# Thirteen warm-up matmuls on a constant's zeros without a wait, and four input loads divided anew between two queues

## The chip, the cores and the metric

The kernel runs on one Trainium2 chip, the same program on each of its 8 cores, each with its own batch element. The metric is the device time of the slowest core, in microseconds. Nothing passes between the cores, so a gain on seven cores is worth nothing if the eighth stays as it is.

## What is computed

For each batch element (512 tokens, 128 channels) the reference normalises the tokens, and adds to them an attention block (layer norm, 16 heads of 8 channels, projection) and a gated feed-forward block that mixes each token with the one before it:

```
x = L0_attn_z
xn = _layernorm(x, axis=-1)
x = x + _L0_attn_ref(xn, ln_w, ln_b, W_qkv, b_qkv, W_proj, b_proj) + _L0_ffn_ref(xn, W_r, W_k, W_v, mu_r, mu_k)
...
    zn = (z - mu) / jnp.sqrt(var + 1e-05) * ln_w + ln_b
    qkv = (zn @ W_qkv + b_qkv).reshape(b, n, 3, H, DH)
    scores = jnp.einsum('bhqd,bhkd->bhqk', q, k) * scale
    attn = jax.nn.softmax(scores, axis=-1)
    msa = jnp.einsum('bhqk,bhkd->bhqd', attn, v)
    return z + msa_cat @ W_proj + b_proj
```

## The kernel before

The order of every engine's work is written out by hand; engines meet at semaphores. The 512 tokens are four tiles of 128, in two halves of two tiles. The stretch that the change touches is the first ten microseconds.

Loads: SyncE (SP) issues the first half of z (L285), the weights of q and k (L286, 128 KB), the other five weights (L287, 320 KB) and two rows of constants (L288). ScalarE (ACT) issues the second half of z (L343) and the column constants (L345), and then waits for the weights of q and k to scale them into `w_first` (L348).

VectorE (DVE) first sets `warm`, a 128x128 tile of zeros (L673). It then waits for z's first half, takes its statistics (L678, L681, L683), waits for the second half and takes those. GpSimd (POOL) turns each half's variance into 1/sqrt (L314). DVE then writes the four normalised tiles `zn` (L608), in its queue behind the statistics of both halves.

TensorE (PE) waits for `warm` (L509) and runs ten warm-up matmuls on it (L504), whose result nobody reads. Each is an fp32 128x128x128 product and shows as two passes in the trace. Then it waits for the identity and turns the four tiles of `zn` (L516); its queue is in order, so the turning can't begin ahead of the end of the warm-ups. ACT writes the turned halves as `zn_T` (L352). PE multiplies them by `w_first` (L458: q of half 0, k of half 0, q of half 1), and ACT and DVE make the stacked q and k of it (`q_hi` L358, `k_hi` L622, `q_pair` L614, `k_pair` L626, `q_st` and `k_st` L633). From there DVE, PE and ACT go through 32 steps of scores, exp and products with v (L434, L381, L452), then the output.

The constant 0.0 of the language (`const_aps`) is a 128x1 tile that POOL sets in the program's preamble, ahead of the barrier behind which the kernel's blocks start.

Of the kernel before, what the change touches and what calls it, by code (L numbers as in the profile page):

```python
# [13 lines left out]
P = 128  # L14
# [3 lines left out]
NT = T // P  # L18
# [8 lines left out]
PAIR = 2  # L27
# [13 lines left out]
EXP_SCALE = SCALE / GROW ** 2  # L41
SHIFT = 60.0
DEN_MIN, DEN_MAX = 1e-27, 1e28
WARM_UP = 10
FIRST = 2 * PAIRS

# [3 lines left out]
W_Q, W_K, W_V, W_PROJ, W_R, W_FK, W_FV = range(7)  # L51
# [10 lines left out]
def build(nc, z, w_all, cols, rows, out):  # L62
    with ExitStack() as ctx:
        def sb(name, shape, dt=F32):
            return ctx.enter_context(nc.sbuf_tensor(name, shape, dt))

        def sem(name):
            return ctx.enter_context(nc.semaphore(name))

        z_sb = sb("z_sb", [P, NT, D])
        w_sb = sb("w_sb", [P, 7, D])
# [4 lines left out]
        row_sb = sb("row_sb", [P, 2, D])  # L77

        ident = sb("ident", [P, P])
        warm = sb("warm", [P, P])  # L80
        ones = sb("ones", [P, 1])
        minus_half = sb("minus_half", [P, NT])
        one_minus_mu = sb("one_minus_mu", [P, 2])
# [55 lines left out]
        bank = ctx.enter_context(nc.psum_tensor("bank", [P, 8, T], F32))  # L139
        S, J, O = 0, 4, 6  # L140
# [11 lines left out]
        s_z = [sem(f"z_half{i}_loaded") for i in range(2)]  # L152
        s_w_qk = sem("w_q_and_w_k_loaded")
# [7 lines left out]
        s_bias = sem("bias_of_q_and_mu_steps_done")  # L161
        s_w_first = sem("weights_of_first_pair_done")
        s_w_second = sem("weights_of_second_pair_done")
        s_warm_in = sem("operand_of_warm_up_set")

        s_bn = sem("bn_stats_done")
        s_mv = sem("mean_var_done")
# [65 lines left out]
        def half(i):  # L233
            return slice(i * HT, (i + 1) * HT)

        def tile(t):
            return slice(t * P, (t + 1) * P)

        def tiles_of(i):
            return slice(i * HTILES, (i + 1) * HTILES)  # L240
# [10 lines left out]
        def step_done(s):  # L251

            return s + 1 + FIRST - PAIRS
# [6 lines left out]
        def first_weights(x):  # L260

            return (w_first[:, x, :].rearrange("p (j r c) -> p j r c", j=GH, r=PARTS),
                    w_sb[:, (W_Q, W_K)[x], :].rearrange("p (j pr c) -> p j pr c", j=GH, pr=NPG)[:, :, 0, :].unsqueeze(2)
                    .to_broadcast([P, GH, PARTS, PAIR_G * DH]))
# [6 lines left out]
        def again_if_needed(eng):  # L272
            eng.wait_ge(s_redo, 1)
            again = eng.alloc_register("again")
            eng.reg_load(again, redo[0:1, 0:1])
            return again
# [4 lines left out]
        @block.sync  # L281
        def _(sp):
            z_tok = z.rearrange("(p t) d -> p t d", t=NT)
            out_tok = out.rearrange("(p t) d -> p t d", t=NT)
            sp.dma_start(z_sb[:, tiles_of(0), :], z_tok[:, tiles_of(0), :]).then_inc(s_z[0], 16)  # L285
            sp.dma_start(w_sb[:, 0:W_V, :], w_all[:, 0:W_V, :]).then_inc(s_w_qk, 16)  # L286
            sp.dma_start(w_sb[:, W_V:, :], w_all[:, W_V:, :]).then_inc(s_w, 16)  # L287
            sp.dma_start(row_sb[:, :, :], rows.partition_broadcast(P)).then_inc(s_rows, 16)  # L288
            for i in range(2):
                sp.wait_ge(s_y, (1, len(Y_PARTS))[i])  # L290
                sp.dma_start(out_tok[:, tiles_of(i), :], y_sb[:, tiles_of(i), :]).then_inc(s_store, 16)
            again = again_if_needed(sp)
            sp.wait_ge(s_store, 32)
            with sp.If_ne(again, 0):
                sp.wait_ge(s_x_y, 1)
                sp.dma_start(out_tok, y_sb[:, :, :]).then_inc(s_store, 16)
                sp.wait_ge(s_store, 48)
# [42 lines left out]

        @block.scalar
        def _(act):
            act.dma_start(z_sb[:, tiles_of(1), :], z.rearrange("(p t) d -> p t d", t=NT)[:, tiles_of(1), :])\  # L343
                .then_inc(s_z[1], 16)
            act.dma_start(col_sb[:, :], cols).then_inc(s_cols, 16)  # L345
            act.wait_ge(s_w_qk, 16)
            for x in range(2):
                nc.scalar.activation(*first_weights(x), ACT.Copy, scale=GROW).then_inc(s_w_first, 1)  # L348
            act.wait_ge(s_cols, 16)
            def zn_turned(i):  # L350
                act.wait_ge(s_zn_ps, i + 1)
                nc.scalar.activation(zn_T[:, half(i)], bank[:, ZN_BANK[i], 0:HT], ACT.Identity, scale=ln_w, bias=ln_b)\  # L352
                    .then_inc(s_zn_T, 1)

            def q_high(i):

                act.wait_ge(s_q_ps, i + 1)
                nc.scalar.activation(q_hi[:, half(i)], bank[:, Q0[i], 0:HT], ACT.Identity, scale=low,  # L358
                                     bias=b_q_low[:, 0:1]).then_inc(s_q_hi0, 1)

            for i in range(2):
                zn_turned(i)
            act.wait_ge(s_bias, 2)
            for i in range(2):
                q_high(i)

            for n in range(FIRST):
                i, pair = divmod(n, PAIRS)
                first = step_banks(pair)[0]
                act.wait_ge(s_scores, n + 1)  # L370
                nc.scalar.activation(probs[:, 0, PAIR * pair:PAIR * (pair + 1), half(i)],  # L371
                                     bank[:, first:first + PAIR, half(i)], ACT.Exp, scale=EXP_SCALE, bias=-SHIFT)\
                    .then_inc(s_probs, 1)
            for s in range(PAIRS, STEPS - PAIRS):
                u, pair = divmod(s, PAIRS)
                heads = slice(PAIR * pair, PAIR * (pair + 1))
                first = step_banks(s)[0]
                if u >= SLOTS:
                    act.wait_ge(s_pv, pv_done(u - SLOTS))
                act.wait_ge(s_scores, step_done(s))  # L380
                nc.scalar.activation(probs[:, u % SLOTS, heads, :], bank[:, first:first + PAIR, :], ACT.Exp,  # L381
                                     scale=EXP_SCALE, bias=-SHIFT).then_inc(s_probs, 1)
                if s == GATE_STEP:
                    act.wait_ge(s_r_ps, 1)
                    nc.scalar.activation(gate[:, :], bank[:, JOB_BANK["ffn_r"], :], ACT.Tanh, scale=0.5)\
                        .then_inc(s_gate, 1)
            u = UNITS - 1
            act.wait_ge(s_pv, pv_done(u - SLOTS))
            act.wait_ge(s_scores, step_done(STEPS - 1))
            for i in range(2):  # L390
                nc.scalar.activation(  # L391
                    probs[:, u % SLOTS, :, half(i)], bank[:, J - PAIR:J + PAIR, half(i)], ACT.Exp, scale=EXP_SCALE,
                    bias=-SHIFT).then_inc(s_probs, 1)

            again = again_if_needed(act)
            with act.If_ne(again, 0):
                for e in range(H):
                    act.wait_ge(s_x_max, 2 * e + 2)
                    for qt in range(NT):
                        nc.scalar.activation(probs[:, 0, qt, :], bank[:, S + qt, :], ACT.Exp, scale=SCALE,  # L400
                                             bias=x_bias[:, qt:qt + 1], accum_out=x_den[:, qt:qt + 1])\
                            .then_inc(s_x_probs, 1)
# [3 lines left out]
        def _(pe):  # L406
# [93 lines left out]
                        mm.then_inc(s_v_ffn, 1)  # L500

            def warm_up(times):
                for i in range(times):
                    mm = nc.tensor.matmul(bank[:, S + PAIR + i % PAIR, 0:P], warm[:, :], warm[:, :], start=True, stop=True)  # L504
                return mm

            skips_exact = pe.mark_branch_hint_location()
            pe.wait_ge(s_warm_in, 1)  # L509
            warm_up(WARM_UP)  # L510
            pe.wait_ge(s_ident, 2)

# [52 lines left out]
            with nc.body("pe_exact", valid_engines=[mybir.EngineType.PE]):  # L565
                pe.wait_ge(s_y, len(Y_PARTS))
                for e in range(H):
                    g, j = divmod(e, GH)
                    if j == 0:
                        for x, w in enumerate((W_Q, W_K)):  # L570
                            for i in range(GH):
                                at = GH * DH * i + DH * g
                                mm = nc.tensor.matmul(bank[CW * i:CW * i + DH, J + x, :], w_sb[:, w, at:at + DH], zn_T[:, :],
                                                      start=True, stop=True)
# [5 lines left out]
                    for qt in range(NT):  # L580
                        mm = nc.tensor.matmul(bank[:, S + qt, :], x_q[rows_of, tile(qt)], x_k[rows_of, :], start=True,
                                              stop=True)
                    mm.then_inc(s_x_scores, 1)
                    pe.wait_ge(s_x_probs, NT * (e + 1))
                    for qt in range(NT):
                        for kt in range(NT):
                            mm = nc.tensor.transpose(bank[:, O, tile(kt)], probs[:, 0, qt, tile(kt)], ident[:, :])
                        mm.then_inc(s_x_turned, 1)
                        pe.wait_ge(s_x_copied, NT * e + qt + 1)
                        for kt in range(NT):  # L590
                            mm = nc.tensor.matmul(bank[:, O + 1, qt * DH:(qt + 1) * DH], x_probs_T[:, tile(kt)],
                                                  v_sb[:, kt, e, 0:DH], start=kt == 0, stop=kt == NT - 1)
                        mm.then_inc(s_x_pv, 1)
                pe.wait_ge(s_x_heads, H)
                for t in range(NT):
                    mm = nc.tensor.transpose(bank[:, J, tile(t)], x_msa[:, t, :], ident[:, :])
# [8 lines left out]
        def _(dve):  # L605
# [57 lines left out]
            def heads_normed(g, n, blocks):  # L663
# [5 lines left out]
                nc.vector.tensor_tensor(msa[:, blocks, DH * g:DH * (g + 1)], o_T[:, g % 2, blocks, 0:DH],  # L669
                                        rden.unsqueeze(2).to_broadcast([P, blocks.stop - blocks.start, DH]), ALU.mult)\  # L670
                    .then_inc(s_msa, 1)

            nc.vector.memset(warm[:, :], 0.0).then_inc(s_warm_in, 1)  # L673

            for i in range(2):
                dve.wait_ge(s_z[i], 16)
# [178 lines left out]
```

## Time and profile before

| | us |
|---|---|
| median of 3 runs (lowest, highest) | 53.37 (53.35, 53.52) |
| the profiled execution's own time | 53.62 |
| its span, first to last instruction, slowest core | 51.8 |
| spans of the 8 cores | 50.0 to 51.8 |
| busy on the slowest core: PE, ACT, DVE, POOL | 43.8, 35.6, 28.5, 9.6 |

A row of the timeline reads: start in us, duration in us, engine, line, operation, tile written <- tiles read, shapes, and the count of the instructions merged into it; in brackets how long the engine was idle ahead of it and what released it. "PE" is the matmul itself, "PEld" the load of its weights, which overlaps.
### The profile page before, as it was taken

To read this page: it belongs to the slowest core of one execution; us is meant where nothing else is said; L and a number is where in the kernel's file an instruction comes from. 1 tells how busy PE (TensorE), PEld (TensorE's weight loads), DVE (VectorE), ACT (ScalarE), POOL (GpSimd) and SP (SyncE) were. 2 spreads that over 40 slices of the span, in tenths; PEclk is the share of its full clock that TensorE was granted. 3 is DMA by queue.
4 is the path that set the end of the run, shared out by engine and by line. 5 is a ranking of instruction groups with operands and counts; after the bars stand their busy time and mean duration, and the time that the engine had idled before them with its cause. 6 is when DMAs were issued, how large, how long until landed. Compare 5 with 4: busy or idle time off the path is not lost.

```text
span 51.8 us, 861 instructions; the slowest of 8 cores (50.0 to 51.8 us)
## 1 busy us (share of the span) xinstructions
PE 43.8 (85%) x306; PEld 19.7 (38%) x306; DVE 28.5 (55%) x92; ACT 35.6 (69%) x42; POOL 9.6 (18%) x21
## 2 busy tenths in 40 slices
PE   1999589998999878999859999997999889873910
PEld 1999248773422012142041313415151322411600
DVE  1009840299999999898993005900019800059860
ACT  0723053449797999997997789599998999950000
POOL 4951996000004950000000000800000000000000
PEclk9999999999999999999999999999999999999997
DMA  0497200000000000000000000000000000000032
GB/s 0 91 274 190 77 30 0 0 0 0 0 0 6 0 0 13 0 0 0 0 0 0 0 0 0 0 0 0 0 13 6 0 0 0 0 0 0 0 125 77
DMA packets 1156, 1.17 MB, mean 23 GB/s; under 512 B 256, under 2 KB 1024, under 8 KB 1152
## 3 DMA queue, kind: packets, MB, share of 16 engines
q1 hardware_dynamic: 864, 0.98, 7.2%
q10 hardware_dynamic: 288, 0.14, 1.2%
q8 instruction: 2, 0.03, 0.2%
q14 instruction: 2, 0.02, 0.1%
HBM read 0.86 MB, written 0.26 MB: 22 GB/s over the span
## 4 chain that ended last, share of the span: by engine, by line
DVE 40%; PE 24%; ACT 17%; issue 7%; DMA 6%; POOL 1%; DVEq 0%; ACTq 0%; POOLq 0%
ACT probs L381 16%; PE bank L452 9%; DMA z_sb<-z 6%; DVE rows_qk L639 5%; PE bank L458 4%; PE bank L462 4%; PE bank L434 3%; DVE mixed L739 3%; DVE q_st L652 3%; PE bank L491 2%; DVE k_st L655 2%; DVE q_hi L649 2%; DVE k_hi L622 2%; DVE k_st L633 2%; DVE xn L608 2%
## 5 line engine op out<-in xcount | busy, mean ns | idle before, releaser
L381 ACT ACTIVATE probs<-bank 128x1024 f32<-128x1024 f32 x28 | 27.0, 1026 | 2.3 <-PE bank L434 1.9
L452 PE MATMUL bank<-probs,v_sb 128*32 128x512 f32 (+1 forms) x160 | 17.2, 517 | 0.5 <-ACT probs L391 0.3
L434 PE MATMUL bank<-q_st,k_st 32*128 32x512 f16 x60 | 10.6, 385 | 1.2 <-ACT probs L381 1.0
L434 PEld LDWEIGHTS bank<-q_st,k_st 32*128 32x128 f16 x60 | 2.6, 91 | 14.8 <-ACT probs L381 9.3
L452 PEld LDWEIGHTS bank<-probs,v_sb 128*32 128x32 f32 x160 | 3.5, 108 | 5.4 <-issue 2.7
L504 PE MATMUL bank<-warm 128*128 128x128 f32 x20 | 4.6, 429 | 1.0 <-DVE warm L673 1.0
L504 PEld LDWEIGHTS bank<-warm 128*128 128x128 f32 x20 | 4.3, 331 | 1.0 <-DVE warm L673 1.0
L458 PE MATMUL bank<-zn_T,w_first 128*128 128x256 f32 x8 | 3.5, 584 | 0.2 <-ACT zn_T L352 0.2
L338 POOL TENSOR_TENSOR k_act<-k_relu 128x512 f32<-128x512 f32 x1 | 1.0, 1041 | 13.6 <-DVE k_relu L743 13.6
L748 DVE SCALAR_TENSOR_TENSOR ffn<-gate,bank 128x512 f32<-128x512 f32 x1 | 0.7, 687 | 5.0 <-PE bank L462 5.0
L758 DVE STREAM_TRANSPOSE o_T<-bank 128x256 f32<-128x256 f32 x2 | 0.9, 450 | 4.6 <-PE bank L452 4.6
L743 DVE TENSOR_SCALAR k_relu<-bank 128x512 f32<-128x512 f32 x1 | 0.7, 692 | 4.1 <-PE bank L491 4.1
L622 DVE TENSOR_SCALAR k_hi<-bank,col_sb 128x128 f16<-128x128 f32 (+1 forms) x3 | 1.2, 390 | 2.9 <-PE bank L458 2.9
L333 POOL TENSOR_TENSOR y_part<-z_sb,xn 128x512 f32<-128x512 f32 x1 | 1.3, 1283 | 7.7 <-DVE xn L608 7.7
L639 DVE STREAM_SHUFFLE rows_qk<-bank 128x512 int32<-128x512 int32 x4 | 2.7, 732 | 0.0
L678 DVE BATCH_NORM_STATS2 bn<-z_sb 128x6 f32<-128x128 f32 x4 | 1.0, 282 | 3.0 <-DMA z_sb<-z 3.0
L352 ACT ACTIVATE zn_T<-bank,col_sb 128x256 f32<-128x256 f32 x2 | 1.1, 564 | 2.1 <-PE bank L516 2.1
L371 ACT ACTIVATE probs<-bank 128x512 f32<-128x512 f32 x4 | 2.1, 594 | 0.6 <-PE bank L417 0.6
L458 PEld LDWEIGHTS bank<-zn_T,w_first 128*128 128x128 f32 x8 | 2.1, 292 | 0.9 <-issue 0.4
L348 ACT ACT_TABLE_LOAD x1 | 1.3, 1283 | 1.6 <-PEq L848 1.6
L358 ACT ACTIVATE q_hi<-bank,b_q_low,col_sb 128x256 f16<-128x256 f32 x2 | 1.1, 564 | 1.8 <-PE bank L458 1.8
L462 PE MATMUL bank<-w_sb,msa_T 128*128 128x128 f32 x8 | 1.4, 300 | 1.0 <-DVE msa_T L763 0.9
(71 smaller groups left out, 52.1 us busy)
## 6 DMA issues: line engine op xcount, KB each, us to landing
w_sb<-w_all SPq DMA_DIRECT2D x1, 320.0 KB, 4.8
out<-y_sb SPq DMA_DIRECT2D x2, 128.0 KB, 1.7
z_sb<-z ACTq DMA_DIRECT2D x1, 128.0 KB, 3.4
z_sb<-z SPq DMA_DIRECT2D x1, 128.0 KB, 3.2
w_sb<-w_all SPq DMA_DIRECT2D x1, 128.0 KB, 3.3
row_sb<-rows SPq DMA_DIRECT2D x1, 128.0 KB, 5.6
col_sb<-cols ACTq DMA_DIRECT2D x1, 5.5 KB, 3.4
```

Source lines behind the costliest of these rows:

```text
L333: nc.gpsimd.tensor_tensor(y_part[:, :, :], z_sb[:, :, :], xn[:, :, :], ALU.add).then_inc(s_base, 1)
L371: nc.scalar.activation(probs[:, 0, PAIR * pair:PAIR * (pair + 1), half(i)], bank[:, first:first + PAIR, half(i)], ACT.Exp, scale=EXP_SCALE ...
L381: nc.scalar.activation(probs[:, u % SLOTS, heads, :], bank[:, first:first + PAIR, :], ACT.Exp, scale=EXP_SCALE, bias=-SHIFT).then_inc(s_pr ...
L434: mm = nc.tensor.matmul(bank[:, at, :], k_st[own, g, tile(kt)], q_st[own, g, :], start=True, stop=True)
L452: mm = nc.tensor.matmul(bank[CW * j:CW * (j + 1), at, 0:tokens.stop - tokens.start], v_sb[:, kt, GH * g + j, :], probs[:, u % SLOTS, j, to ...
L458: return nc.tensor.matmul(bank[:, at, to], w, zn_T[:, half(i)], start=True, stop=True)
L462: mm = nc.tensor.matmul(bank[:, at, tile(to0 + n)], of[:, tile(t)], w, start=True, stop=True)
L504: mm = nc.tensor.matmul(bank[:, S + PAIR + i % PAIR, 0:P], warm[:, :], warm[:, :], start=True, stop=True)
L622: nc.vector.tensor_scalar(k_hi[:, a:b], k_keys(a, b), low, None, ALU.mult).then_inc(s_k_hi, 1)
L639: nc.vector.stream_shuffle(rows_qk[:, g2, x, :].bitcast(I32), bank[:, JOB_BANK["qk"], :].bitcast(I32), rows_from).then_inc(s_qk_rows, 1)
L652: nc.vector.scalar_tensor_tensor(q_st[:, g, :], q_rows, bias, q_hi[:, :], ALU.add, ALU.subtract)\
L739: nc.vector.scalar_tensor_tensor(mixed[:, i, :], xn_T[:, P:P + T], col_sb[:, C_MU + i:C_MU + i + 1], mix_t[:, i, :], ALU.mult, ALU.add).th ...
```

## The change

Ten warm-up matmuls become thirteen. They read the preamble's zeros, so the tile `warm`, its memset on DVE and PE's wait for it go. SP now issues both halves of z, one behind the other, and then the 320 KB of weights and the rows; ACT issues the column constants and then the weights of q and k.

```
-WARM_UP = 10
+WARM_UP = 13
...
-        warm = sb("warm", [P, P])
...
-            sp.dma_start(z_sb[:, tiles_of(0), :], z_tok[:, tiles_of(0), :]).then_inc(s_z[0], 16)
-            sp.dma_start(w_sb[:, 0:W_V, :], w_all[:, 0:W_V, :]).then_inc(s_w_qk, 16)
+            for i in range(2):
+                sp.dma_start(z_sb[:, tiles_of(i), :], z_tok[:, tiles_of(i), :]).then_inc(s_z[i], 16)
...
-            act.dma_start(z_sb[:, tiles_of(1), :], z.rearrange("(p t) d -> p t d", t=NT)[:, tiles_of(1), :])\
-                .then_inc(s_z[1], 16)
             act.dma_start(col_sb[:, :], cols).then_inc(s_cols, 16)
+            act.dma_start(w_sb[:, 0:W_V, :], w_all[:, 0:W_V, :]).then_inc(s_w_qk, 16)
...
             def warm_up(times):
+                zeros = nc.const_aps.tensor(0.0, [P, P])
                 for i in range(times):
-                    mm = nc.tensor.matmul(bank[:, S + PAIR + i % PAIR, 0:P], warm[:, :], warm[:, :], start=True, stop=True)
-                return mm
+                    nc.tensor.matmul(bank[:, S + PAIR + i % PAIR, 0:P], zeros, zeros, start=True, stop=True)
...
-            pe.wait_ge(s_warm_in, 1)
...
-            nc.vector.memset(warm[:, :], 0.0).then_inc(s_warm_in, 1)
```

## Rows read from the trace of the kernel before

**Rows 1.** The view of the cores: span and mean granted clock of each.
```profile
core 0: 51.8 us, clock 0.995
core 1: 50.7 us, clock 1.000
core 2: 51.8 us, clock 0.967
...
core 4: 51.7 us, clock 0.967
...
core 6: 50.5 us, clock 0.994
core 7: 50.0 us, clock 1.000
```

**Rows 2.** The chain that ended last, core 0: start us, us, what.
```profile
0.73 3.22 DMA z_sb<-z
...
5.83 0.36 DVE zn L608
```

**Rows 3.** The timeline of core 0, all engines but PE.
```profile
0.24 0.10 POOL L848 MEMSET const-float32-0.0<- 128x1 f32 x1 [0.24 <-issue]
...
0.82 0.17 DVE L673 MEMSET warm<- 128x128 f32 x1 [0.82 <-PEq L848]
...
4.46 0.51 ACT L348 ACTIVATE w_first<-w_sb 128x128 f32<-128x128 f32 x2 [1.53 <-DMA w_sb<-w_all]
...
4.79 0.48 DVE L678 BATCH_NORM_STATS2 bn<-z_sb 128x6 f32<-128x128 f32 x2
```

**Rows 4.** The timeline of core 0, PE alone.
```profile
1.04 4.64 PE L504 MATMUL bank<-warm 128*128 128x128 f32 x20 [1.04 <-DVE warm L673]
6.32 1.31 PE L516 MATMUL bank<-ident,zn 128*128 128x128 f32 x4 [0.64 <-DVE zn L608]
7.80 2.79 PE L458 MATMUL bank<-zn_T,w_first 128*128 128x256 f32 x6 [0.16 <-ACT zn_T L352]
10.42 1.05 PE L462 MATMUL bank<-w_sb,zn_T 128*128 128x128 f32 x8
```

**Rows 5.** The timeline of core 1, DVE and PE.
```profile
5.82 1.32 DVE L608 TENSOR_SCALAR zn<-z_sb,mean_var,rstd 128x128 f32<-128x128 f32 x4
...
6.32 1.21 PE L516 MATMUL bank<-ident,zn 128*128 128x128 f32 x4 [0.64 <-DVE zn L608]
7.62 1.53 PE L458 MATMUL bank<-zn_T,w_first 128*128 128x256 f32 x6
```

**Rows 6.** The timeline of core 2, PE.
```profile
1.04 3.93 PE L504 MATMUL bank<-warm 128*128 128x128 f32 x20 [1.04 <-DVE warm L673]
6.23 1.21 PE L516 MATMUL bank<-ident,zn 128*128 128x128 f32 x4 [1.25 <-DVE zn L608]
7.53 2.90 PE L458 MATMUL bank<-zn_T,w_first 128*128 128x256 f32 x6
```

**Rows 7.** The windows of core 2, half a microsecond each.
```profile
4.00:4.50 0.50, 0.50 (x6) 0.50 (x6) 0.50 (x4) 0.03 (x1) 0.00 (x0) 1.00 1.30 282
...
7.50:8.00 0.50, 0.47 (x1) 0.50 (x2) 0.00 (x0) 0.50 (x1) 0.50 (x1) 0.50 0.09 14
```

**Rows 8.** The timeline of core 3, PE.
```profile
1.04 4.18 PE L504 MATMUL bank<-warm 128*128 128x128 f32 x20 [1.04 <-DVE warm L673]
6.02 1.17 PE L516 MATMUL bank<-ident,zn 128*128 128x128 f32 x4 [0.80 <-DVE zn L608]
```

**Rows 9.** The timeline of core 4, DVE and PE.
```profile
5.63 1.28 DVE L608 TENSOR_SCALAR zn<-z_sb,mean_var,rstd 128x128 f32<-128x128 f32 x4
...
6.12 1.17 PE L516 MATMUL bank<-ident,zn 128*128 128x128 f32 x4 [1.11 <-DVE zn L608]
```

**Rows 10.** The timeline of core 6, ACT and DVE.
```profile
4.63 0.51 ACT L348 ACTIVATE w_first<-w_sb 128x128 f32<-128x128 f32 x2 [1.70 <-DMA w_sb<-w_all]
4.64 0.48 DVE L678 BATCH_NORM_STATS2 bn<-z_sb 128x6 f32<-128x128 f32 x2
...
5.65 1.32 DVE L608 TENSOR_SCALAR zn<-z_sb,mean_var,rstd 128x128 f32<-128x128 f32 x4
```

More of the change, by code:

```diff
@@ L163, in build @@
         s_w_second = sem("weights_of_second_pair_done")
-        s_warm_in = sem("operand_of_warm_up_set")
         s_bn = sem("bn_stats_done")
```

## The prediction, made before the change was run

> **What bounds the kernel now.** I read the view of the cores first, because the metric is the slowest of eight. The spans fall into two groups [rows 1]: cores 0, 2 and 4 at 51.7 to 51.8 us, the others (1, 6 and 7 are shown) at 50.0 to 50.7. So the question is less what bounds a core than what sets three of them apart. The mean clock gives a first hint: 0.967 on cores 2 and 4. The chain of waits of core 0 begins with the landing of z and leads through the statistics to `zn` at 5.83 [rows 2], so the beginning lies on the path, and what is behind it follows at its distance.
>
> Then the timelines, side by side. Cores 0 and 1 write `zn` at 5.83 and 5.82 [rows 2, 5], and on both PE begins to turn it at 6.32. But the six passes of L458 take 2.79 us on core 0 and 1.53 us on core 1 [rows 4, 5], and the spans differ by 1.1 us [rows 1]. A second pair says the same: cores 4 and 6 write `zn` at 5.63 and 5.65 [rows 9, 10] and end at 51.7 and 50.5. **TensorE at its lower clock in the projections costs 1.1 to 1.2 us on the path**, and nothing behind gives it back. I use 1.15.
>
> Two ways lead there. On core 2 the pace rises near 4.1 us: it starts six passes in the half microsecond from 4.0 [rows 7], where the slow pace (20 passes in 4.64 us, 0.232 us each [rows 4]) makes two. So its warm-ups end at 4.97, PE idles 1.25 us, turns `zn` in 1.21 us, and from 7.5 the granted clock is 0.50 (1.2 GHz) [rows 6, 7]; L458 takes 2.90 us. Core 4 is of this kind, with 1.11 us of idleness [rows 9]. Core 3 idled 0.80 us [rows 8] and isn't among the slow ones. On core 0 the pace never rises in the warm-ups: they run to 5.68, PE idles 0.64 us, and turning and projections still go at the slow pace [rows 4]. Core 1 has the same warm-ups and the same gap and is faster in L516 already (1.21 against 1.31 us [rows 4, 5]). The same program, and the clock rises at another moment on each core; with eight cores one is nearly always among the losers.
>
> **The change, part by part.**
>
> *The wait and the memset.* DVE's memset runs from 0.82 to 0.99 and PE starts at 1.04 [rows 3, 4]. The zeros that PE will read are set at 0.24 to 0.34, ahead of the barrier. No row shows when PE itself is through the barrier; the bounds are a little ahead of 0.82 and the old 1.04. I take 0.82, the start of the nearest engine: 0.22 us earlier. On DVE the memset lay in the wait for z (to 3.95 [rows 2]) and is worth nothing.
>
> *Three more warm-ups*, six passes. At the slow pace 6 x 0.232 = 1.39 us; at the fast one 0.13 us each (eight passes of L462 in 1.05 us [rows 4]), 0.79 us. That one zero column, read again and again, loads as quickly as a full tile no row shows; the nearest row is the same shape's 0.232 us, which I take, and 10% either way would be 0.6 us of a whole slow warm-up at most. The new end of the warm-ups:
> - Core 2's kind: 4.97 - 0.22 + 0.79 = 5.54 (0.1 less, as one more pass is done before the rise). `zn` lets PE start at 6.23 [rows 6]; the idle stretch falls from 1.25 to 0.7 to 0.8 us, as on core 3.
> - Core 3's kind: 5.22 - 0.22 + 0.79 = 5.79, idle 0.23 us.
> - Core 0's kind: 0.82 + 26 x 0.232 = 6.85. No gap at all is left ahead of `zn`, ready for PE at 6.32 [rows 4], and the clock should be up by about then, as it was on core 1 in spite of a gap.
>
> So cores 0, 2 and 4 each gain 1.15 us. **What it costs:** the turning is queued behind the warm-ups, ACT's `zn_T` behind the turning, and the chain behind that. A half is turned once its second tile is, and that tile is written 0.33 us after the first (a quarter of 1.32 [rows 5]); so what moves is only what the warm-ups overrun 6.32 + 0.33 = 6.65, less the one pass (0.13) that stands ahead of it: 6.52. On core 0 that is 6.85 - 6.52 = 0.33, of which some 0.05 is the drain of the last pass: 0.28 us. On core 1, where the clock rises ahead of 6.32, about 0.1. Cores that get z early (core 7, span 50.0) pay up to half a microsecond, which the slowest doesn't see.
>
> *The loads.* The first half of z keeps its place (issued 0.73, landed 3.95 [rows 2]) and has the small columns beside it instead of the second half. Gain 0 to 0.3 us. The second half takes the slot of the weights of q and k, which were there at 4.46 [rows 3]. DVE takes the second half at 4.79 [rows 3]: 0.33 us of cover on core 0. On core 6 the slot's landing starts ACT at 4.63 and DVE takes the half at 4.64 [rows 10]: no cover. If the first half comes earlier the second becomes the gate, since `zn` stands behind both halves' statistics in DVE's queue (from 4.79 to 5.83, 1.04 us). So `zn` moves by -0.3 to +0.2 us. I take 0: on core 0's kind the warm-ups' end is the gate and hides a gain. The weights of q and k go second on ACT's queue, in the place of the columns, at about the same time as before. Even half a microsecond later than 4.46 they are scaled (0.51 us) by 5.5, and PE wants them at 7.62 at the earliest [rows 5]: 2 us of cover, and behind it each us is a us. The columns go ahead of them and come sooner. The 320 KB stay third on SP behind as many bytes. ACT issues two transfers and SP four, as before, so the table load and the rows keep their places: nothing.
>
> **The sum**, on the profiled execution (53.62 us: the span of 51.8 and 1.8 around it). Core 0: 51.8 - 1.15 + 0.28 = 50.93. Core 1: 50.7 + 0.1 = 50.8. Core 2: 51.8 - 1.15 = 50.65. The slowest is 50.93, 0.87 less than 51.8: 52.75. The median of the runs is 0.25 us under the profiled one; the saving carries over: 53.37 - 0.87 = **52.5 us**. The ends: PE starting at 1.04 adds 0.2; z's landings and another mix of the cores' phases are worth -0.4 to +0.3. The forecast's own range is 52.1 to 52.85.
>
> **The rivals.**
> 1. *The clock still falls or stays low on one core*, 12%. For it: core 2 lost it although PE was turning tiles from 6.23 to 7.44, so the turning doesn't seem to hold it; and a core whose clock rises still earlier than at 4.1 would idle about 0.9 us, between the 0.80 after which core 3 was fast and the 1.11 after which core 4 wasn't. Against: on the eight cores here no gap over 0.8 us would be left. One core is enough: it ends near 51.7 as before, and the time is 53.3 to 53.4. That the change doesn't do what it says is this case too.
> The Trainium skill (TensorE: Matmul & The Clock Gate, Part 4: PE-mode transpose) says that matmuls in transpose mode don't count as PE activity for the clock in the way of others. Core 2's fall behind 1.21 us of turning agrees [rows 6, 7]; by that rule alone I would give this rival 20%, with the same 53.3 to 53.4.
> 2. *Slower: the tail of the warm-ups without the clock*, 7%. If one core's clock stays low behind thirteen warm-ups as core 0's did behind ten, it has the slow projections and the overrun: 51.8 + 0.33, so 53.7. It decides from where the warm-ups end behind 6.52 with the clock still low. For it: core 0 went at the slow pace through L458, though PE had been busy 4.64 us of the 5.28 ahead of the turning. Against: there is no gap in the new stretch.
> 3. *z's second half comes late*, 0.4 us or more behind its cover, and `zn` with it, 8%: the clock's gain stays, 52.8 to 53.1. For it core 6's missing cover; against, the slot carries the same bytes as before.
> 4. *Nothing overruns and z comes earlier*, 6%: no core has its rise late, the first half lands 0.3 us sooner: 50.5 us of span, 52.0 to 52.1.
>
> **How the numbers follow.** The forecast has 67%. The range 52.05 to 53.05 holds it, nearly all of rival 3 and most of rival 4, and leaves out rivals 1 and 2, 2 in 10. A measurement of this kernel tells 0.3% (0.16 us) from no change. Faster: 67, 8, 6 and the lower edge of rival 1, 82%; within: the rest of rival 1, 10%; slower: rival 2 and a rest, 8%.
>
> **What would show it.** PE's first L504 near 0.8 with 26 passes; no granted clock of 0.50 behind 7 us and L458's six passes near 1.53 us on all eight cores; the spans within 1 us of each other where it was 1.8; on cores of core 0's kind L516 starting right behind the warm-ups; DVE's second pair of statistics following the first without a wait. I am wrong if a core keeps L458 near 2.8 us, if warm-ups end behind 6.9 us, or if DVE waits for z's second half by over 0.3 us.

## The result, and the profile after

| | before | after |
|---|---|---|
| median, us (lowest to highest) | 53.45 (53.35 to 53.55), 4 runs | 52.81 (52.68 to 52.90), 4 runs |
| ratio, 95% interval | | 0.9879 [0.9847, 0.9911] |
| the profiled execution's own time | 53.62 | 52.77 |
| spans of the 8 cores | 50.0 to 51.8 | 49.7 to 50.9 |

The kernel is 0.64 us (1.2%) faster; 52.5 was forecast, within 52.05 to 53.05, and a saving of 0.87. The interval above and the one ratio given further on leave out executions over 1.5% above a kernel's quickest, as slow ones; with ten warm-ups that would leave out most executions of the kernel before on the other chips, so the medians of the experiments are over all executions. The view of the cores of the changed kernel, to be held against [rows 1]:

```profile
core 0: 50.4 us, clock 0.983
core 1: 50.2 us, clock 0.994
core 2: 50.5 us, clock 0.997
...
core 4: 50.8 us, clock 1.000
...
core 6: 50.9 us, clock 0.996
core 7: 49.7 us, clock 0.989
```

The upper group is gone: no core is beyond 50.9. The mean clock says little by itself, as a core's clock also falls at the very end, when PE has nothing left to do. The timeline of the slowest core, 6, DVE, ACT and PE, shows the beginning (line numbers are lower by 2 to 6 than in the kernel before):

```profile
0.96 5.62 PE L502 MATMUL bank<-const-float32-0.0 128*128 128x128 f32 x26 [0.96 <-PEq L842]
3.50 0.49 DVE L672 BATCH_NORM_STATS2 bn<-z_sb 128x6 f32<-128x128 f32 x2 [3.50 <-DMA z_sb<-z]
...
5.19 0.49 DVE L672 BATCH_NORM_STATS2 bn<-z_sb 128x6 f32<-128x128 f32 x2 [0.78 <-DMA z_sb<-z]
5.35 0.51 ACT L345 ACTIVATE w_first<-w_sb 128x128 f32<-128x128 f32 x2 [2.43 <-DMA w_sb<-w_all]
...
6.07 0.60 DVE L604 TENSOR_SCALAR zn<-z_sb,mean_var,rstd 128x128 f32<-128x128 f32 x2
...
6.56 0.50 PE L512 MATMUL bank<-ident,zn 128*128 128x128 f32 x2
...
7.87 1.53 PE L455 MATMUL bank<-zn_T,w_first 128*128 128x256 f32 x6
```

The last row is the gain: six passes of the projections in 1.53 us, where cores 0 and 2 needed 2.79 and 2.90 [rows 4, 6]. All eight cores show 1.53. The second and third rows are what was given back. z's first half is there at 3.50, sooner than core 0's 3.95 [rows 2], but the second only at 5.19, and DVE stands 0.78 us for it. So `zn` starts at 6.07, later than on any core before (5.83 [rows 2]), and with it everything behind. The chain of waits of that core names the same transfer:

```profile
0.72 0.38 SPq L284
1.16 4.01 DMA z_sb<-z
5.19 0.49 DVE bn L672 x2
```

The warm-ups end at 6.58 here, just when the first tile is ready, and cost nothing on this core.

### The profile page after: what moved, and what is told of

It reads as the page before. It is cut to its first block, busy times and chain, and to the rows that moved or that the text cites. A ratio compares the mean times of both kernels' runs of the same rounds, so it can differ in the third digit from the quotient of the medians.

```text
span 50.9 us, 872 instructions; the slowest of 8 cores (49.7 to 50.9 us)
## 1 busy us (share of the span) xinstructions
PE 43.2 (85%) x312; PEld 19.6 (39%) x312; DVE 28.3 (56%) x91; ACT 35.6 (70%) x42; POOL 9.7 (19%) x21
## 4 chain that ended last, share of the span: by engine, by line
DVE 41%; PE 22%; ACT 17%; DMA 8%; issue 6%; POOL 2%; SPq 1%; DVEq 0%; ACTq 0%
ACT probs L378 16%; PE bank L449 9%; DMA z_sb<-z 8%; DVE rows_qk L635 5%; PE bank L459 4%; PE bank L431 3%; DVE mixed L733 3%; DVE q_st L648 3%; PE bank L488 2%; DVE k_st L651 2%; DVE q_hi L645 2%; PE bank L455 2%; DVE k_hi L618 2%; DVE k_st L629 2%; DVE xn L604 2%
## 5 line engine op out<-in xcount | busy, mean ns | idle before, releaser
L502 PE MATMUL bank<-const-float32-0.0 128*128 128x128 f32 x26 | 5.6, 412 | 1.0 <-PEq L842 1.0
L502 PEld LDWEIGHTS bank<-const-float32-0.0 128*128 128x128 f32 x26 | 5.4, 323 | 1.0 <-issue 1.0
L455 PE MATMUL bank<-zn_T,w_first 128*128 128x256 f32 x8 | 2.2, 401 | 0.0
L345 ACT ACTIVATE w_first<-w_sb 128x128 f32<-128x128 f32 x2 | 0.5, 301 | 2.4 <-DMA w_sb<-w_all 2.4
L655 DVE STREAM_TRANSPOSE o_T<-bank 128x512 f32<-128x512 f32 x3 | 2.1, 707 | 0.0
```

The source lines that it names most:

```text
L455: return nc.tensor.matmul(bank[:, at, to], w, zn_T[:, half(i)], start=True, stop=True)
L502: nc.tensor.matmul(bank[:, S + PAIR + i % PAIR, 0:P], zeros, zeros, start=True, stop=True)
L655: nc.vector.transpose(o_T[:, g % 2, :, :].rearrange("p b c -> p (b c)"), bank[:, O + g % 2, :])\
```

## The experiments

They ran on three further chips, four kernels on each, the kernel before beside them. There the kernel before varied more than in the first four runs: on the second chip from 52.40 to 55.20 us in 23 executions. In only four of those 23 (52.40, 52.41, 52.48, 52.56) did no core reach a span of 51.4. I call a core of 51.4 us or more "slow core"; before, 30 of 184 were. The bound alone doesn't tell why a core is slow: a lost clock, a late z and an overrun of the warm-ups all lengthen a span. A mean clock of 0.96 to 0.97 marks a core whose clock rose and fell again, as on cores 2 and 4 [rows 1]. A mean clock near 1.00 marks nothing: core 0 ran its projections at the slow pace and has 0.995 [rows 1, 4].

| warm-ups | wait | loads | chip | median, us (range) | executions | slow cores |
|---|---|---|---|---|---|---|
| 10 (before) | yes | old | 2 | 53.80 (52.40 to 55.20) | 23 | 30 of 184 |
| 13 (after) | no | new | 2 | 52.89 (52.56 to 55.97) | 10 | 5 of 80 |
| 13 | no | old | 2 | 52.89 (52.77 to 52.98) | 6 | 0 of 48 |
| 10 | yes | new | 2 | 54.14 (53.76 to 55.11) | 6 | 19 of 48 |
| 13, weights held | no | new | 2 | 52.85 (52.59 to 53.43) | 12 | 1 of 96 |
| 10 (before) | yes | old | 3 | 54.04 (52.53 to 55.03) | 11 | 22 of 88 |
| 10 | no | old | 3 | 53.76 (53.53 to 54.97) | 7 | 18 of 56 |
| 11 | no | old | 3 | 53.36 (52.30 to 54.32) | 8 | 7 of 64 |
| 12 | no | old | 3 | 52.66 (52.52 to 53.21) | 6 | 1 of 48 |
| 16 | no | old | 3 | 53.47 (53.34 to 53.52) | 6 | 16 of 48 |
| 10 (before) | yes | old | 4 | 53.65 (52.54 to 55.34) | 11 | 21 of 88 |
| 13 (after) | no | new | 4 | 52.85 (52.62 to 53.15) | 6 | 0 of 48 |
| 12 | no | old | 4 | 53.04 (52.49 to 53.25) | 6 | 1 of 48 |
| 12 | no | new | 4 | 54.41 (52.74 to 54.72) | 6 | 4 of 48 |
| 13 | yes | old | 4 | 53.05 (52.82 to 53.27) | 6 | 1 of 48 |

### The change again, and its two halves apart

My theory after the first profile (A): the clock's gain is whole, and z's second half gave part of it back. The rival (B): the loads are harmless, and the overrun of the warm-ups took it.

The changed kernel itself:

> The changed kernel itself, to stand on the same chip beside the next three. Both theories: 52.7 to 52.9 us against 53.4 for the kernel before, ratio 0.986 to 0.990.

Measured 52.89. Four of its five slow cores are in one execution of 55.97 us, in which one whole die ran at mean clocks of 0.83 to 0.89; nothing is read from them. The fifth is a single core at 52.8 us with clock 0.967, in an execution of 54.72: even thirteen warm-ups left one core out, once in the 20 executions on three chips. The changed kernel's eight quickest executions beside the four quickest of the kernel before give a ratio of 1.0079 [1.0027, 1.0131]: when no core is slow, the old kernel is the quicker one. The change buys its median with that.

The warm-ups alone, the loads as before:

```
-            for i in range(2):
-                sp.dma_start(z_sb[:, tiles_of(i), :], z_tok[:, tiles_of(i), :]).then_inc(s_z[i], 16)
+            sp.dma_start(z_sb[:, tiles_of(0), :], z_tok[:, tiles_of(0), :]).then_inc(s_z[0], 16)
+            sp.dma_start(w_sb[:, 0:W_V, :], w_all[:, 0:W_V, :]).then_inc(s_w_qk, 16)
...
+            act.dma_start(z_sb[:, tiles_of(1), :], z.rearrange("(p t) d -> p t d", t=NT)[:, tiles_of(1), :])\
+                .then_inc(s_z[1], 16)
             act.dma_start(col_sb[:, :], cols).then_inc(s_cols, 16)
-            act.dma_start(w_sb[:, 0:W_V, :], w_all[:, 0:W_V, :]).then_inc(s_w_qk, 16)
```

> The changed kernel's thirteen warm-ups on the preamble's zeros without a wait, with the four loads divided as in the kernel before. Theory A (the clock's gain is whole on every core, and what is missing of it was given back by z's second half, which lands late on SP's queue): 52.3 to 52.6, that is 0.2 to 0.5 us under the changed kernel; DVE takes the second half without a wait on all cores, L458's six passes stay at 1.53 us. Theory B (the loads are harmless and the warm-ups' overrun took the rest): 52.7 to 52.9, as the changed kernel.

Measured 52.89, the changed kernel's own median: theory A's gain of 0.2 to 0.5 us is refuted. The slowest core, 6, of this kernel's timeline tells why:

```profile
0.96 5.91 PE L503 MATMUL bank<-const-float32-0.0 128*128 128x128 f32 x26 [0.96 <-PEq L843]
...
4.93 0.48 DVE L673 BATCH_NORM_STATS2 bn<-z_sb 128x6 f32<-128x128 f32 x2
...
5.94 1.32 DVE L605 TENSOR_SCALAR zn<-z_sb,mean_var,rstd 128x128 f32<-128x128 f32 x4
6.66 0.98 PE L513 MATMUL bank<-ident,zn 128*128 128x128 f32 x4
...
7.94 1.53 PE L456 MATMUL bank<-zn_T,w_first 128*128 128x256 f32 x6 [0.29 <-ACT zn_T L350]
```

DVE waits for nothing, but here the clock rose late, the warm-ups end at 6.87 and PE turns from 6.66 instead of 6.44 (0.5 behind `zn`, as on core 1 before [rows 5]). The projections start at 7.94; without the overrun they stand 1.80 us behind `zn` (7.62 less 5.82 [rows 5]), at 7.74. So the overrun costs 0.20 us on this core, and B holds for it. Two causes reach nearly the same height, z's second half on one core and a late clock on another, and taking away the first leaves the other.

The loads alone, with ten warm-ups, the memset and the wait:

> The changed kernel's loads alone, with the ten warm-ups on the memset tile and its wait. Theory A: some cores keep the slow projections (six passes near 2.8 us) and z's second half comes later, 53.4 to 53.8, ratio 1.000 to 1.008. Theory B: as before, 53.3 to 53.5. A third, that the loads' division brings part of the gain because z's first half lands sooner: 53.0 to 53.2.

Measured 54.14, in the direction of theory A and beyond its 53.8. The third reading, that the loads gain by themselves, is out. 19 of 48 cores are slow, against 30 of 184. The timelines of cores 1 and 2, DVE and PE, and then a pair of rows from core 0:

```profile
1.04 4.01 PE L503 MATMUL bank<-warm 128*128 128x128 f32 x20 [1.04 <-DVE warm L672]
...
6.07 0.49 PE L515 MATMUL bank<-ident,zn 128*128 128x128 f32 x2 [1.02 <-DVE zn L607]
...
7.38 2.64 PE L457 MATMUL bank<-zn_T,w_first 128*128 128x256 f32 x6
...
5.60 0.49 DVE L677 BATCH_NORM_STATS2 bn<-z_sb 128x6 f32<-128x128 f32 x2 [1.26 <-DMA z_sb<-z]
...
8.45 2.59 PE L457 MATMUL bank<-zn_T,w_first 128*128 128x256 f32 x6
...
6.48 0.51 ACT L347 ACTIVATE w_first<-w_sb 128x128 f32<-128x128 f32 x2 [3.56 <-DMA w_sb<-w_all]
...
7.59 1.53 PE L457 MATMUL bank<-zn_T,w_first 128*128 128x256 f32 x6 [0.50 <-ACT zn_T L351]
```

Core 1 is the old loss of the clock, behind 1.02 us of idleness. Core 2, whose warm-ups had run at the slow pace to their end, adds 1.26 us of waiting for z's second half. Core 0 shows a cost that I had excluded: the weights of q and k are there only at 6.48, and ACT scales them ahead of its `zn_T` in its queue, so a cover that I put at 2 us was used up and the projections start at 7.59 where `zn` at 5.29 would have let them at 7.09.

Are the second half's neighbours to blame? The changed kernel, with SP waiting for z's second half ahead of the 320 KB:

```
+            sp.wait_ge(s_z[1], 16)
             sp.dma_start(w_sb[:, W_V:, :], w_all[:, W_V:, :]).then_inc(s_w, 16)
```

> The changed kernel with SP holding the 320 KB of weights and the rows until z's second half has landed. If the second half is late because the weights behind it and beside it take the DMA engines' time (A1): it lands about 0.3 to 0.6 us sooner, DVE no longer waits for it, 52.4 to 52.6. If it is late just because it is issued second (A2): nothing changes at the second half, 52.7 to 52.9. If the 320 KB then come too late for v's product (issued near 4.5, landing near 7.5 to 8.5, wanted near 8.7): up to 0.3 us are lost on some cores.

Measured 52.85: the time is the one of A2. Cores 2 and 4 of its timeline, DVE and PE:

```profile
5.29 0.49 DVE L673 BATCH_NORM_STATS2 bn<-z_sb 128x6 f32<-128x128 f32 x2 [1.23 <-DMA z_sb<-z]
...
4.82 0.60 DVE L605 TENSOR_SCALAR zn<-z_sb,mean_var,rstd 128x128 f32<-128x128 f32 x2
...
8.10 1.53 PE L456 MATMUL bank<-zn_T,w_first 128*128 128x256 f32 x6 [0.59 <-ACT zn_T L350]
```

The second half still came at 5.29 on core 2, with the 320 KB not yet issued, so these are not what holds it back there, and core 5 is like it (5.24). On both the weights of q and k came late too (5.43 and 5.45, at most 4.29 on the others); whether these 128 KB, which ACT issues at the same time, hold z back was not tried. But on the other six cores DVE took the second half at 3.93 to 4.09; in the changed kernel's three profiles only 6 of 24 cores had it that early. One profile can't settle it, but A1 may hold on most cores. The time can't tell A1 from A2 here, because on five of the eight cores the warm-ups ended at 6.58 to 6.87. Core 4 had its `zn` at 4.82, the earliest of the eight, and began the projections at 8.10 because its warm-ups ran to 6.87: 1.5 us of early z were worth nothing.

### The number of warm-ups

To separate the start without a wait from the number, and to find the price on both sides, I varied the number alone, with the old loads.

> Ten warm-ups on the preamble's zeros without a wait, loads as in the kernel before: only the earlier start is new (0.96 instead of 1.04), so the warm-ups end 0.08 us sooner. If it is the number of warm-ups that keeps the clock (theory C), some core is still caught with the slow projections in most executions: median 53.4 to 53.9, as the kernel before, cores at 51.5 to 52.3 in about one case of six. If it is the missing wait (rival), no core is caught: 52.4 to 52.6.

Ten: 53.76, and 18 of 56 cores slow. Leaving out the wait doesn't keep the clock. Core 7 of its timeline, PE:

```profile
0.96 3.93 PE L503 MATMUL bank<-const-float32-0.0 128*128 128x128 f32 x20 [0.96 <-PEq L843]
...
6.02 1.21 PE L513 MATMUL bank<-ident,zn 128*128 128x128 f32 x4 [1.12 <-DVE zn L605]
...
7.32 2.80 PE L456 MATMUL bank<-zn_T,w_first 128*128 128x256 f32 x6
```

This core's clock rose and fell again. Core 2 of the same profile (span 53.2 us, mean clock 1.000) is of another kind, and dearer:

```profile
0.96 4.62 PE L503 MATMUL bank<-const-float32-0.0 128*128 128x128 f32 x20 [0.96 <-PEq L843]
...
8.09 2.90 PE L456 MATMUL bank<-zn_T,w_first 128*128 128x256 f32 x6
10.79 1.91 PE L460 MATMUL bank<-w_sb,zn_T 128*128 128x128 f32 x8
```

All twenty passes of its warm-ups ran at the slow pace, and so did the projections and the eight passes behind them (1.91 us; 1.05 on core 0 before [rows 4], where the clock was up by then). With ten warm-ups, over these experiments, 64 of the 110 slow cores have a mean clock of 0.96 to 0.97, and 46 one of 0.99 to 1.00, ten of them at 53.0 us or more. Four of the 46 lie in traces, and on all four, as on core 0 before [rows 4], the warm-ups were slow to their last pass. With eleven, and with twelve on the new loads, all 11 slow cores have 0.96 to 0.97. So more passes seem to do two things: one more leaves no core of the second kind, and two or three more close the gap in which the first kind loses its clock.

> Eleven warm-ups without a wait, old loads. Warm-ups end by 0.96 + 22 x 0.229 = 6.0 on the latest core, ahead of most cores' need for PE (5.6 to 6.4), so no overrun is left. Theory C with a cover that is nearly enough: most executions without a caught core at 52.4 to 52.6, a few at 53.3 to 53.9; median 52.5 to 52.7. If eleven don't hold the clock, as ten: 53.4 to 53.9. If the overrun costs nothing (rival), it is no better than thirteen: 52.9.

Eleven: 53.36, but no execution is near it. Four lie at 52.30 to 52.73, four at 53.98 to 54.32, and only the latter hold slow cores, each with a mean clock of 0.963 to 0.967: 52.30 is the quickest of any execution here. I had expected most to be clean; it was half. Cores 1 and 3, PE:

```profile
0.96 4.15 PE L503 MATMUL bank<-const-float32-0.0 128*128 128x128 f32 x22 [0.96 <-PEq L843]
...
6.72 1.35 PE L513 MATMUL bank<-ident,zn 128*128 128x128 f32 x4 [1.61 <-DVE zn L605]
...
8.03 2.90 PE L456 MATMUL bank<-zn_T,w_first 128*128 128x256 f32 x6
...
0.96 4.04 PE L503 MATMUL bank<-const-float32-0.0 128*128 128x128 f32 x22 [0.96 <-PEq L843]
...
6.29 1.21 PE L513 MATMUL bank<-ident,zn 128*128 128x128 f32 x4 [1.28 <-DVE zn L605]
...
7.59 1.53 PE L456 MATMUL bank<-zn_T,w_first 128*128 128x256 f32 x6
```

z came late on core 1, PE idled 1.61 us and the clock was lost. Core 3 idled 1.28 us and kept it, more than the 1.12 us after which core 7 with ten lost it. On core 1 the granted clock fell while PE was turning, between 7.0 and 7.5:

```profile
7.00:7.50 0.50, 0.37 (x3) 0.18 (x2) 0.50 (x2) 0.18 (x1) 0.42 (x3) 0.91 0.33 64
7.50:8.00 0.50, 0.50 (x2) 0.19 (x2) 0.04 (x1) 0.38 (x1) 0.50 (x2) 0.50 0.11 40
```

> Twelve warm-ups without a wait, old loads. They end by 0.96 + 24 x 0.229 = 6.46 on the latest core. Overrun theory: no core caught, slowest core between those of eleven and thirteen, 52.6 to 52.75. Rival (overrun free): 52.9 as thirteen.

Twelve: 52.66 on this chip, inside the forecast. Its one slow core has 51.4 us at a mean clock of 1.000; its execution wasn't traced, so whether z or the clock made it late stays open. In the timeline of core 5 the warm-ups end late and the projections still begin at 7.68, close to the 7.62 that z alone set on core 1 [rows 5]:

```profile
0.96 5.48 PE L503 MATMUL bank<-const-float32-0.0 128*128 128x128 f32 x24 [0.96 <-PEq L843]
...
7.68 1.53 PE L456 MATMUL bank<-zn_T,w_first 128*128 128x256 f32 x6 [0.42 <-ACT zn_T L350]
```

> Sixteen warm-ups, old loads: three more than the changed kernel. Overrun theory: on the core whose clock rises last (near 6.8) they end near 7.65 instead of 6.87, so its span grows by 0.8 us and the median with it, 52.9 to 53.6 or 53.8; cores whose clock rises near 4.3 end theirs at 6.5 and pay 0.3. Rival (the warm-ups are off the path): 52.9 and all starts of L458 as with thirteen.

Sixteen: 53.47, 0.6 us over the 52.89 of thirteen (on another chip), a little under the 53.6 to 53.8 that I had put for it. In its trace no core lost the clock, L456 takes 1.53 us on all eight, and the two slow cores are slow by the overrun; none of the 16 has a mean clock below 0.993. Core 0:

```profile
0.96 6.59 PE L503 MATMUL bank<-const-float32-0.0 128*128 128x128 f32 x32 [0.96 <-PEq L843]
...
5.24 1.32 DVE L605 TENSOR_SCALAR zn<-z_sb,mean_var,rstd 128x128 f32<-128x128 f32 x4
...
8.58 1.53 PE L456 MATMUL bank<-zn_T,w_first 128*128 128x256 f32 x6 [0.59 <-ACT zn_T L350]
```

`zn` is ready to be turned from 5.7, and the projections begin at 8.58, 1.54 us behind 5.24 + 1.80.

### Which of the two a better version would take

The last four ran on one chip. The changed kernel again, and twelve with the old loads again:

> The changed kernel again, beside the next three on one chip: 52.8 to 52.95 as in both measurements so far.

> Twelve warm-ups without a wait and the old loads, the best so far (52.67 on another chip). If the optimum between lost clock and overrun is real: 52.6 to 52.75, 0.2 us under the changed kernel beside it. If it was that chip: 52.85 to 52.95.

52.85 and 53.04. The advantage of twelve didn't return; its ranges on the two chips overlap, and I can't say that it beats thirteen. In the profiled execution core 4 held it up, with `zn` at 5.99 and projections at 7.96: a late z and a late clock together.

> The changed kernel with twelve warm-ups. With thirteen both divisions of the loads gave 52.89, as the overrun covered the difference. If the new loads hold back z's second half on some core of nearly every execution, this stays at 52.8 to 52.95 and stands 0.1 to 0.3 over the old loads with twelve. If the loads are neutral: 52.65 to 52.7, as with the old ones.

54.41, worse than both expectations and than the kernel before beside it. Four of six executions have a slow core, each with a mean clock of 0.965 to 0.968; with the old loads none in twelve executions has that. Core 1, DVE and PE:

```profile
0.96 4.65 PE L502 MATMUL bank<-const-float32-0.0 128*128 128x128 f32 x24 [0.96 <-PEq L842]
...
5.85 0.48 DVE L672 BATCH_NORM_STATS2 bn<-z_sb 128x6 f32<-128x128 f32 x2 [0.97 <-DMA z_sb<-z]
...
7.23 0.49 PE L512 MATMUL bank<-ident,zn 128*128 128x128 f32 x2 [1.62 <-DVE zn L604]
...
8.60 2.83 PE L455 MATMUL bank<-zn_T,w_first 128*128 128x256 f32 x6
```

z's second half at 5.85 (the first had come at 3.98) opens a gap of 1.62 us behind the warm-ups, and the clock goes. So the two parts of the change are tied: the new loads ask for the thirteenth warm-up, which the old ones hardly do.

Thirteen with the wait and the memset, one number changed in the kernel before:

```
-WARM_UP = 10
+WARM_UP = 13
```

> The kernel before with thirteen warm-ups and nothing else: memset, wait and loads stay. Count alone: no core caught and the warm-ups end 0.08 us later than in the changed kernel, 52.9 to 53.0. If the missing wait carried part of the gain: 53.2 or more.

53.05, 0.05 us beyond the 52.9 to 53.0 of the reading that the number does it. Core 2:

```profile
1.04 5.80 PE L504 MATMUL bank<-warm 128*128 128x128 f32 x26 [1.04 <-DVE warm L673]
...
7.87 1.53 PE L458 MATMUL bank<-zn_T,w_first 128*128 128x256 f32 x6 [0.59 <-ACT zn_T L352]
```

Against 53.65 beside it that is 0.60 of the 0.80 us that the whole change has on that chip. The rest, 0.2 us, is about the 0.08 us of the earlier start and the spread of six executions; it isn't resolved further.

## Why the prediction was right, and where its terms were off

**The clock in the projections, 1.15 us: right, and shown.** The size came from two pairs of cores. All 24 cores in the three profiles of the changed kernel have 1.53 us. From ten over eleven to twelve warm-ups slow cores go from 18 of 56 over 7 of 64 to 1 of 48, and thirteen put into the kernel before, nothing else changed, bring 0.60 of the 0.80 us. As a price for every slow clock 1.15 is too low: the two traced cores on which it stayed low beyond the projections end at 53.0 and 53.2.

**No gap over 0.8 us left, so no core caught: right in the first four runs, too neat as a rule.** The limit between 0.80 and 1.11 us was read from two cores. With eleven, 1.28 us was borne; in the changed kernel 1.10 us was borne on core 3 of the third measurement; and one core in 20 executions was caught after all; in the other direction, 1.02 us lost it on core 1 with the new loads and ten. Rival 1 is thus rare, not excluded. The length of the gap alone doesn't decide; what does beside it no run here isolates. The clock also rises at another moment on each core. The Trainium skill (TensorE: Matmul & The Clock Gate, Part 1, on the warm-up budget) says that the number of slow matmuls differs from run to run with the phase of the chip's own count. The traces agree: 26 warm-up passes end at 5.50 on core 3 of the changed kernel and at 6.58 on core 6.

**PE starts at 0.82: missed.** It starts at 0.96, and the timeline names PE's own queue, at the line that sets up the program, as the releaser. The wait and the memset cost 0.08 us, not 0.22. My upper bound of 0.2 us for it holds.

**The warm-ups' end and its overrun, 6.85 and 0.28 us: right in kind, the number by luck.** 6.87 was measured where the clock rose last, at 0.20 us for that core. But two errors cancel in it: PE started 0.14 us later than I had it, and 26 passes took 5.91 us where 26 x 0.232 are 6.03. In the changed kernel's first profile no warm-ups ended behind 6.58. A zero column read again loads as fast as a full tile: with ten, the pass count and pace are the old ones.

**z's loads, taken at 0: missed.** I had its parts (the first half earlier by 0 to 0.3, the second without cover on core 6), and put the later half at 0.2 us at worst. The first half came at 2.97 to 3.74 on the eight cores, where it had been 3.36 to 4.01. The second began DVE's second pair at up to 5.19, and at 5.61 on another chip, where I had put the slot at 4.46 to 4.63. The slowest core's `zn` was so 0.24 us later than 5.83. My own sign of being wrong here, DVE waiting over 0.3 us for the second half, came true on three of eight cores (0.64, 1.00 and 0.78 us). The profiled execution came out at 52.77 where my sum said 52.75; that is luck, not my path: I had the slowest core late by 0.28 us of overrun, and it was late by 0.24 us of z. Rival 3 happened beside the forecast case: 5.19 is 0.40 us behind the 4.79 at which DVE took the second half on core 0 before [rows 3]. The median, 52.81, stands at that rival's lower edge. "Over 2 us of cover" for the weights of q and k was also too much; they came at up to 5.35, and in the experiment above at 6.48.

**"The saving carries over" to the median: the step that made 52.5 of 52.75, and missed.** I took the median 0.25 us under the profiled execution, as it was before. That was the chance of one execution: in the changed kernel the median is 0.04 us above it, and this term is nearly all of the 0.3 us between 52.5 and 52.81. The saving was 0.87 us in my sum and 0.64 between the medians. The spans came within 1.2 us of each other, not within 1. The metric is the largest of eight cores, each with two gates: the later of the warm-ups' end and `zn`. My sum took the gates of cores whose z and clock were seen together in one execution. Other cores are the late ones in each execution, and the largest of eight lies near the bad end of both gates. The old loads, which take away DVE's wait, left 52.89; holding the weights back, which brought z early on six of eight cores in its profile, left 52.85.

## What to carry to other kernels

When cores with the same program fall into two groups, lay the timelines of a pair side by side and look for the row that differs, before asking what bounds a core. Warm-up work is insurance with a premium: too little loses 1.1 us or more on some core, and three matmuls too many cost 0.6 us of the median (0.79 us of work at the fast pace); its number must fit the latest arrival of the data behind it, so it is to be set anew when the loads change. And a kernel whose time is the slowest of eight random draws has to be judged by many executions, with the cores counted one by one.

## What the runs showed that was not expected

- The kernel before has executions of 52.40 to 52.56 us, and none of the changed one's 20 is quicker than 52.56. Its usual 53.4 to 54.1 is made by one slow core of the eight, or a few: 19 of 23 executions on the second chip have at least one.
- With ten warm-ups some cores are dearer than my 1.15 us: where the clock hasn't risen by the end of the warm-ups, it can stay low beyond the projections, and the two traced cores of this kind end at 53.0 and 53.2 us.
- PE turning tiles doesn't keep the clock: with eleven warm-ups core 1 turned for 1.35 us from 6.72, longer than the 1.21 us at the full clock; the granted clock fell meanwhile, and its projections took 2.90 us. The Trainium skill (TensorE: Matmul & The Clock Gate, Part 4) says that transposes don't count as PE activity in the way of other matmuls. The trace agrees, but the 1.61 us of idleness ahead of the turning may have a part in the fall; no run here varied the turning by itself.
- Issued second on SP's queue, z's second half landed up to 4.01 us behind its issue in the changed kernel's profile (core 6), and DVE waited for it. With the same bytes first on ACT's queue DVE's second pair of statistics follows the first by 0.81 or 0.82 us on every core of every profile here, without a wait.
- A core that gets everything early gains nothing while its own warm-ups run: `zn` at 4.82 and projections at 8.10.
